# Ordering the columns of an FP8 adjacency matrix by source block, so that ScalarE writes runs of eight bytes

## The chip, the cores and the metric

The kernel runs on one core of a Trainium2 chip. The metric is the time of one execution on the device in microseconds (us), and the text compares medians of such times. The core has five engines that run side by side: TensorE (PE in the profile, with its weight loads as PEld), VectorE (DVE), ScalarE (ACT), GpSimd (POOL) and SyncE (SP), which here only issues transfers.

## What is computed

Two graph layers over 6250 nodes of 64 features and 200,000 edges, sorted by their destination. The first is a relational layer, the second consists of two mean aggregations ("SAGE") over the same edges:

```python
h = jnp.maximum(_layernorm(x, axis=-1), 0.0)
msg = einsum('ebo,eb->eo', einsum('ei,bio->ebo', h[src], weight), w_comp[etype]) * edge_weight[:, None]
x = x + relu(segment_sum(msg, dst) + bias)                      # layer 0

h = jnp.maximum(_layernorm(x, axis=-1), 0.0)
def sage(x): return segment_sum(x[src], dst) / max(count, 1) @ W_l + b_l + x @ W_r
x = x + sage(relu(sage(h)))                                     # layer 1
```

## The kernel before

The aggregations of layer 1 are made dense. While layer 0 gathers its rows, the kernel also counts the edges into an adjacency matrix A of FP8 numbers, and layer 1 then multiplies by A on TensorE.

Layer 0 is a loop of 49 steps (`STEPS`) with 8 groups (`U`) in each, 392 groups in all. A group is 4 tiles of 128 edges. For each group GpSimd issues 4 indirect transfers (`gather_group`, line 580), which fetch 128 rows each of the normalised features into `rows`. VectorE builds one-hots of the destinations (`hot`, line 1082) and weighs them (`wts`, line 942), TensorE multiplies (`products`, line 1336), and VectorE adds the result into `acc` (`add_sums`, line 1063). There are 8 buffers of rows, so the gather of a group waits for the products of the group eight before it and for the indices that ScalarE copies after them (`copy_idx`, line 627):

```python
pool.wait_ge(ready, it * U + (GROUPS * max(k - 1, 0) + u + 1))
pool.wait_ge(mm_done, it * U + (GROUPS * k + u + 1))
```

Both counters have a head start of 8.

The adjacency counts go by windows, two in each group (`WPS` = 16 in a step). A window is 8 destination nodes (`WD`) by all sources. For it VectorE writes three pairs of one-hots: `row_hot` (line 1031, the source's place within its block of 128) and `col_hot` (line 1045, destination and source block together, 392 columns = 8 nodes x 49 blocks). TensorE multiplies them (`window`, line 1319) into a PSUM bank of 128 x 392 counts. ScalarE reads the bank twice: line 701 writes it as FP8 into `a_half`, the half-matrix of 64 destinations, whose layout is half, block, destination; line 704 sums what lies above 16, a check. Two PSUM banks and two sets of one-hots alternate: the next-but-one window waits for line 704, and the next-but-one one-hots for the window product.

When 64 destinations are full, SyncE stores the half-matrix into `a_dram`. The loop also carries the end of layer 0 for one block of nodes in each step and a part of the first dense pass (`early_sums`, line 1369). After the loop a sum of `faults` decides whether the dense passes may be used; they load chunks of `a_dram` and multiply (line 1447).

The column of an edge is found by comparing a key with a row of numbers, `iota_q`. The key of an edge is 49 times its destination plus its source block, less the window's base. Each engine runs its own instruction stream in the order in which it is written, and semaphores tie the streams together.

Of the kernel before, what the change touches and what calls it, by code (L numbers as in the profile page):

```python
# [6 lines left out]
def gnn_kernel(nc, x, src, dst, etype, weight_e, w_basis, w_comp, bias,  # L7
# [20 lines left out]
    f32, bf16, i32, u32 = mybir.dt.float32, mybir.dt.bfloat16, mybir.dt.int32, mybir.dt.uint32  # L28
    f16, f8 = mybir.dt.float16, mybir.dt.float8e4
    ALU, ACT, AX = mybir.AluOpType, mybir.ActivationFunctionType, mybir.AxisListType.X  # L30

    P = 128
# [16 lines left out]
    TALL = BLK * P  # L49
    NBLK = -(-N // P)  # L50
# [8 lines left out]
    WD = 8  # L59
    WCOL = WD * NBLK  # L60
    WVIS = 3
    WPS = 2 * U
    NW = WPS * STEPS
    WP, WC = 112, NW // 112
    HW = WPS // 2
# [23 lines left out]
    with ExitStack() as ctx:  # L89
        def sb(name, shape, dt):  # L90
            return ctx.enter_context(nc.sbuf_tensor(name, shape, dt))
# [19 lines left out]
        arena_coef = sb("arena_coef", [P, (STEPS + 1) * ST * NB], f32)  # L111
# [23 lines left out]
        def in_arena_win(n, dt):  # L135
# [4 lines left out]
        iota_l = sb("iota_l", [P, P], f16)  # L140
# [7 lines left out]
        a_half = edge_rows_f[:, :, :, :].rearrange("p a b e -> p (a b e)")[:, 0:NBLK * HDST // 2].bitcast(f8).rearrange(  # L148
            "p (h b d) -> p h b d", h=2, b=NBLK)
# [26 lines left out]
        scratch = arena_coef[:, 2 * TALL:3 * TALL]  # L176
        wbase_i = arena_coef[:, 3 * TALL:3 * TALL + NW].bitcast(i32)
        iota_w_i = arena_coef[:, 3 * TALL + NW:3 * TALL + NW + WCOL].bitcast(i32)
        tile_high = arena_win[:, NW:NW + TALL]
        shift_i = arena_rows[:, a_words - XMAX:a_words].bitcast(i32)  # L180
        rows_flat = rows[:, :, :, :].rearrange("p u t d -> p (u t d)")
# [80 lines left out]
        pool_consts = sem("pool_consts")  # L262
# [104 lines left out]
        a_buf = [arena[:, 0:a_words].bitcast(f8).rearrange("p (h n) -> p h n", h=CH)  # L367
                 for arena in (arena_coef, arena_cols, acc[:, 0, :])]
        BUF2 = [(FULLC - n) % NBUF for n in range(NBUF)]
        POOL_CONSTS = 17  # L370

        def late_from(c):

# [5 lines left out]
        def _(sp):  # L379
# [3 lines left out]
            for dram, tile, s in ((dst, dst_rows, s_dst), (src, src_rows, s_src), (weight_e, wgt_rows, s_wgt)):  # L383
# [9 lines left out]
                         etype.rearrange("(a b) -> a b", a=16)).then_inc(types_stored, 16)  # L393
            sp.wait_ge(pool_consts, POOL_CONSTS)
            sp.dma_start(types_dram[E:(STEPS + 2) * ST * SUB].rearrange("(a b) -> a b", a=64),
# [141 lines left out]
        def _(pool):  # L537
# [7 lines left out]
            pool.iota(shift_i[:, :], [[-WIN, XMAX]], base=-WIN, channel_multiplier=0).then_inc(pool_consts, 1)  # L545
            pool.iota(thr_i[:, :], [[WD, WC]], base=0, channel_multiplier=WD * WC).then_inc(pool_consts, 1)
            pool.iota(wbase_i[:, :], [[WCOL, NW]], base=0, channel_multiplier=0).then_inc(pool_consts, 1)
            pool.iota(iota_w_i[:, :], [[1, WCOL]], base=0, channel_multiplier=0).then_inc(pool_consts, 1)
            pool.memset(ident[:, :], 0.0).then_inc(pool_consts, 1)
            pool.memset(from_parts[:, :], 0.0).then_inc(pool_consts, 1)  # L550
            pool.wait_ge(pool_consts, 13)
            pool.affine_select(out=ident[:, :], in_=ident[:, :], compare_op=ALU.not_equal, fill=1.0, base=0,
                               pattern=[[-1, P]], channel_multiplier=1).then_inc(pool_consts, 1)

# [45 lines left out]
        def _(act):  # L600
# [44 lines left out]
            act.dma_start(tables[0].rearrange("(p j) d -> p j d", p=XP), xc[0:XP, :, :]).then_inc(table_stored, 16)  # L645
            act.wait_ge(pool_consts, POOL_CONSTS)

# [32 lines left out]
            with act.Fori(0, STEPS) as it:  # L680
                for u in range(U):
                    if u == 2:
                        copy_early(it * 2, it, 1)
                    if u == 6:
                        copy_early(it * 2 + 1, it, 0)
                    if u == 2:
                        blk_deviation(it, 0, bass.ds(act.snap(blk, min_val=0, max_val=NBLK - 2), 1))
                    if u == 4:
                        blk_transposed(it, 0)
                    for j in range(2):  # L690
                        s = 2 * u + j
                        act.wait_ge(win_mm, it * WPS + (s + 3))
                        if s == 0:
                            act.wait_ge(early_mm, it * 2 + 1)
                        if s == HW:
                            act.wait_ge(early_mm, it * 2 + 2)
                        if s % HW == 0:
                            act.wait_ge(a_stored[s // HW], it * 16 + 16)
                        act.sem_inc(copies_begun, 1)
                        win = ps[:, 3 + j, 0:WCOL]  # L700
                        act.activation(a_half[:, s // HW, :, (s % HW) * WD:(s % HW + 1) * WD].rearrange("p b d -> p d b"),  # L701
                                       win.rearrange("p (d b) -> p d b", b=NBLK), ACT.Copy, saturate=True)
                        act.wait_ge(win_read, it * WPS + (s + 2))
                        act.activation(above[:, :], win, ACT.Relu, bias=neg_exact[:, 0:1],  # L704
                                       accum_out=above_sum[:, bass.ds(it * WPS + s, 1)]).then_inc(win_read, 1)

                    act.wait_ge(mm_done, it * U + (U + u + 1))
                    copy_idx((it + 1) * ST + u * TPG, u, idx_ready)
                act.reg_mov(blk, blk_next)
                act.reg_mov(blk_next, it)  # L710
# [53 lines left out]
        def _(dve):  # L764
# [74 lines left out]

            dve.wait_ge(pool_consts, POOL_CONSTS)  # L840
            link(dve.tensor_copy(thr[:, 0, :], thr_i[:, :]))
# [14 lines left out]
            dve.tensor_copy(iota[:, :], iota_i[:, :])  # L856
            dve.tensor_copy(shift[:, :], shift_i[:, :])
            dve.tensor_copy(wbase[:, :], wbase_i[:, :])
            dve.tensor_copy(iota_l[:, :], iota_w_i[:, 0:P])
            dve.tensor_copy(iota_q[:, :], iota_w_i[:, :])  # L860
            link(dve.tensor_single_scalar(rel_i[:, :], rel_i[:, :], NR - 1, ALU.bitwise_and))
            link(dve.tensor_copy(rel_of_p[:, :], rel_i[:, :]))
# [750 lines left out]
```

## Time and profile before

| | |
|---|---|
| median of 3 runs | 2517.1 us (2513.47, 2517.1, 2528.23) |
| span of the profiled execution | 2527.2 us (10.1 above the median; the slowest of the three runs is 2528.23) |
| busy: PE, DVE, ACT, POOL | 1765.5, 1589.7, 1887.4, 1610.6 us |
| line 701 (FP8 copy) | 784 of 1883 ns on ACT |
| line 580 (gathers) | 1568 of 1016 ns on POOL |

No time outside the span is listed for the profiled execution; the three times are runs of the same kernel. Busy time is what an engine spent in instructions. It does not say whether anyone waited for that engine, so the rows below also show what each engine waited for, and stretches in order of time.

### The profile page before, as it was taken

Reading aid. Unit: us, or ns where it says so; the run is one execution under the profiler, and the core shown is the slowest. Engines: PE = TensorE matmul, PEld = TensorE weight load, DVE = VectorE, ACT = ScalarE, POOL = GpSimd, SP = SyncE. Lnnn points to the kernel's source line nnn. Section 1 sums busy time; section 2 is a strip of 40 time slices with the busy share of each in tenths; the row PEclk is TensorE's granted clock in tenths of the full one; section 3 lists DMA queues with packets and bytes.
Section 4 is the critical chain, followed back from the end, with each engine's and each line's share of the span. In section 5 each row is a group of like instructions: output and inputs, shape, how many; then the busy total and the mean of one; then the engine's idle time right before and its main releaser. Section 6 shows DMA issues by size and latency. Waiting matters only on the chain.

```text
span 2527.2 us, 65157 instructions
## 1 busy us (share of the span) xinstructions
PE 1765.5 (70%) x16490; PEld 1158.3 (46%) x16491; DVE 1589.7 (63%) x7261; ACT 1887.4 (75%) x3221; POOL 1610.6 (64%) x1598
## 2 busy tenths in 40 slices
PE   1467767676766776676777766776667776577899
PEld 0244445444544544444444544444444444454565
DVE  6677777767776677777776777766767676211100
ACT  3499899998988898989898899888988889100000
POOL 2777777777777777777777777777777777000000
PEclk8577676766676677767666677766766676567899
DMA  5322222222222222222222222222222223334374
GB/s 148 92 65 58 65 64 65 60 62 60 62 60 60 57 65 56 64 57 64 57 64 56 57 64 65 56 65 56 64 56 58 56 64 55 82 98 156 122 284 177
DMA packets 296943, 195.47 MB, mean 77 GB/s; under 512 B 178254, under 2 KB 243190, under 8 KB 296410
## 3 DMA queue, kind: packets, MB, share of 16 engines
q1 hardware_dynamic: 238164, 135.87, 18.8%
q0 software_dynamic: 50512, 52.28, 11.1%
q10 hardware_dynamic: 8000, 5.00, 0.7%
q14 instruction: 252, 2.06, 0.3%
q8 instruction: 15, 0.25, 0.0%
HBM read 144.97 MB, written 48.81 MB: 77 GB/s over the span
## 4 chain that ended last, share of the span: by engine, by line
POOL 44%; issue 19%; PE 17%; DMA 7%; ACT 4%; DVE 4%; SPq 3%; DVEq 1%; POOLq 1%; ACTq 0%
POOL rows L580 44%; PE ps L1447 7%; PE ps L1319 5%; ACT arena_win L704 3%; DMA arena_cols<-a_dram 2%; PE ps L1369 2%; DMA arena_coef<-a_dram 2%; PE ps L1336 2%; SPq L492 2%; DMA rows<-table,idx 2%; DVE arena_win L1045 1%; DVE arena_win L1031 1%; PE ps L1457 1%; DMA acc<-a_dram 1%; SPq L387 1%
## 5 line engine op out<-in xcount | busy, mean ns | idle before, releaser
L580 POOL DMA_INDIRECT rows<-table,idx x1568 | 1592.5, 1016 | 483.5 <-issue 476.1
L701 ACT ACTIVATE edge_rows_f<-ps 128x392 fp8e4<-128x392 f32 x784 | 1476.2, 1883 | 246.3 <-PE ps L1319 245.4
L1319 PE MATMUL ps<-arena_win 128*128 128x392 bf16 x2352 | 752.3, 447 | 242.1 <-ACT arena_win L704 157.2
L1031 DVE TENSOR_SCALAR arena_win<-iota_l,keys 128x128 bf16<-128x128 f16 x2352 | 466.2, 270 | 351.8 <-PE ps L1319 346.8
L1045 DVE TENSOR_SCALAR arena_win<-iota_q,key_rel 128x392 bf16<-128x392 f16 x2352 | 672.7, 329 | 0.0
L704 ACT ACTIVATE arena_win<-ps,neg_exact 128x392 bf16<-128x392 f32 x784 | 645.7, 824 | 0.0
L1336 PE MATMUL ps<-wts,rows 128*64 128x48 f32 x6272 | 362.5, 276 | 290.2 <-DMA rows<-table,idx 249.5
L1336 PEld LDWEIGHTS ps<-wts,rows 128*64 128x64 f32 x6272 | 311.7, 187 | 493.0 <-issue 407.5
L1319 PEld LDWEIGHTS ps<-arena_win 128*128 128x128 bf16 x2352 | 209.2, 116 | 459.5 <-ACT arena_win L704 273.2
L1369 PEld LDWEIGHTS ps<-edge_rows_f,arena_rows 128*97 128x97 bf16 x4802 | 344.6, 163 | 30.8 <-issue 13.5
L1369 PE MATMUL ps<-edge_rows_f,arena_rows 128*97 128x64 fp8e4 x4802 | 339.5, 238 | 0.0
L942 DVE TENSOR_TENSOR wts<-hot,arena_coef 128x384 f32<-128x384 f32 x392 | 214.5, 547 | 0.0
L704 ACT ACTIVATION_READ_ACCUMULATOR arena_win<-ps,neg_exact x784 | 153.8, 196 | 0.0
L725 ACT ACTIVATE acc<-ps 32x512 f32<-32x512 f32 (+1 forms) x13 | 7.3, 562 | 182.7 <-PE ps L1474 182.7
L924 DVE TENSOR_SCALAR types_hot<-types,rel_of_p 128x1024 bf16<-128x1024 int32 x50 | 38.7, 774 | 153.5 <-issue 149.7
L721 ACT ACTIVATE acc<-ps 97x512 f32<-97x512 f32 (+1 forms) x26 | 14.9, 573 | 159.7 <-PE ps L1447 159.7
L1309 PE MATMUL ps<-comp_parts,types_hot 128*128 128x16 bf16 x1200 | 40.2, 175 | 123.3 <-DVE types_hot L924 123.0
L1309 PEld LDWEIGHTS ps<-comp_parts,types_hot 128*128 128x128 bf16 x1200 | 35.8, 104 | 154.9 <-issue 154.9
L1082 DVE TENSOR_TENSOR hot<-iota,arena_cols 128x96 f32<-128x96 f32 x392 | 97.4, 248 | 0.0
L1246 DVE TENSOR_TENSOR node_rows_a<-ps,recip_cnt 128x256 f32 (+1 forms) x13 | 5.3, 409 | 123.3 <-PE ps L1457 123.3
L1225 DVE TENSOR_SCALAR recip_cnt<-ps 128x4 f32 (+1 forms) x13 | 2.1, 162 | 127.4 <-PE ps L1460 121.9
L627 ACT ACTIVATE idx<-arena_cols 128x4 int32 (+1 forms) x400 | 80.6, 203 | 0.0
(175 smaller groups left out, 1245.3 us busy)
## 6 DMA issues: line engine op xcount, KB each, us to landing
a_dram<-edge_rows_f SPq DMA_DIRECT2D x101, 392.0 KB
types<-types_dram SPq DMA_DIRECT2D x204, 128.0 KB
rows<-table,idx POOLq DMA_INDIRECT x1568
keys<-keys_dram SPq DMA_DIRECT2D x784, 3.0 KB
arena_cols<-a_dram SPq DMA_DIRECT2D x4, 3136.0 KB, 10.4
acc<-a_dram SPq DMA_DIRECT2D x4, 3136.0 KB, 11.5
arena_coef<-a_dram SPq DMA_DIRECT2D x4, 3136.0 KB, 10.3
arena_coef<-a_dram SPq DMA_DIRECT2D x1, 2496.0 KB, 26.2
```

What stands on the lines that cost most here:

```text
L580: pool.indirect_dma_start(rows[:, u, t, :], None, tables[k], bass.IndirectOffsetOnAxis(ap=idx[:, u, t:t + 1].bitcast(u32), axis=0),).then_ ...
L627: act.activation(idx[:, u, :], src_cols[:, bass.ds(tile0, TPG)], ACT.Copy).then_inc(ready, 1)
L701: act.activation(a_half[:, s // HW, :, (s % HW) * WD:(s % HW + 1) * WD].rearrange("p b d -> p d b"), win.rearrange("p (d b) -> p d b", b=N ...
L704: act.activation(above[:, :], win, ACT.Relu, bias=neg_exact[:, 0:1], accum_out=above_sum[:, bass.ds(it * WPS + s, 1)]).then_inc(win_read, 1)
L942: return dve.tensor_tensor(into, hots.unsqueeze(2).to_broadcast([P, TPG, NB, WIN]), cf.unsqueeze(3).to_broadcast([P, TPG, NB, WIN]), ALU.mult)
L1031: dve.tensor_scalar(row_hot[:, j, v, :], iota_l[:, :], keys[:, 2 * u + j, v, 1:2], None, ALU.is_equal)
L1045: ins = dve.tensor_scalar(col_hot[:, j, v, :], iota_q[:, :], key_rel[:, u % 2, j, v:v + 1], None, ALU.is_equal)
L1082: dve.tensor_tensor(hot[:, u % 2, :, :], iota_w, rel.unsqueeze(2).to_broadcast([P, TPG, WIN]), ALU.is_equal).then_inc(onehot_ready if k == ...
L1319: ins = pe.matmul(ps[:, 3 + j, 0:WCOL], row_hot[:, j, v, :], col_hot[:, j, v, :], start=v == 0, stop=v == WVIS - 1)
L1336: ins = pe.matmul(ps[half * D:(half + 1) * D, slot, 0:2 * WIN], rows[:, u, t, :], weights[:, t, 2 * half:2 * half + 2, :].rearrange("p b w ...
L1369: ins = pe.matmul(early_ps, parts1[:, b, :], a_half[:, h, b, :], start=b == 0, stop=b == NBLK - 1)
L1447: ins = pe.matmul(ps[0:H3W, bank, 0:halves * HDST], parts[:, b, :], a_buf[buf][:, 0:halves, b * HDST:(b + 1) * HDST], start=q == 0, stop=q ...
```

## The change

The 392 columns of a window change their order. Before, a column was destination x 49 + block; now it is block x 8 + destination. `iota_q` carries the numbers in this order (the values 0, 49, 98, ..., 343, 1, 50, ...), so the same keys pick the new columns. The copy on ScalarE then reads the PSUM bank in order, as before, and writes for each block the 8 neighbouring bytes of its 8 destinations, where it wrote for each destination 49 bytes that stood 64 apart. The bytes of `a_half` are the same in the same places. The row 0 to 127 for `iota_l`, which was the first part of the same numbers, gets an iota of its own.

```diff
+        iota_l_i = arena_coef[:, 3 * TALL + NW + WCOL:3 * TALL + NW + WCOL + P].bitcast(i32)
...
-        POOL_CONSTS = 17
+        POOL_CONSTS = 18
...
-            pool.iota(iota_w_i[:, :], [[1, WCOL]], base=0, channel_multiplier=0).then_inc(pool_consts, 1)
+            pool.iota(iota_l_i[:, :], [[1, P]], base=0, channel_multiplier=0).then_inc(pool_consts, 1)
+            pool.iota(iota_w_i[:, :], [[1, NBLK], [NBLK, WD]], base=0, channel_multiplier=0).then_inc(pool_consts, 1)
...
-            pool.wait_ge(pool_consts, 13)
+            pool.wait_ge(pool_consts, 14)
...
-                        act.activation(a_half[:, s // HW, :, (s % HW) * WD:(s % HW + 1) * WD].rearrange("p b d -> p d b"),
-                                       win.rearrange("p (d b) -> p d b", b=NBLK), ACT.Copy, saturate=True)
+                        act.activation(a_half[:, s // HW, :, (s % HW) * WD:(s % HW + 1) * WD],
+                                       win.rearrange("p (b d) -> p b d", d=WD), ACT.Copy, saturate=True)
...
-            dve.tensor_copy(iota_l[:, :], iota_w_i[:, 0:P])
+            dve.tensor_copy(iota_l[:, :], iota_l_i[:, :])
```

Line numbers after the added lines grow by one, and from line 549 on by two.

The streams of the engines keep their instructions and their order, but for one added iota at the start of GpSimd's. Before, from the iota of the window bases to the first gathers (`arena_coef` holds the numbers, `key_rows` lies in `arena_rows`):

```order
L547 IOTA arena_coef 128x784
L548 IOTA arena_coef 128x392
L549 MEMSET ident 128x128
L550 MEMSET from_parts 97x33
L552 AFFINE_SELECT ident<-ident 128x128
```

And after the change, in the same place:

```order
L548 IOTA arena_coef 128x784
L549 IOTA arena_coef 128x128
L550 IOTA arena_coef 128x392
L551 MEMSET ident 128x128
L552 MEMSET from_parts 97x33
L554 AFFINE_SELECT ident<-ident 128x128
```

The iota of 128 columns is new, and all that follows on GpSimd stands one place later.

In the loop on ScalarE, a group before (the shape is that of the written pattern: partitions, then 8 destinations, then 49 blocks):

```order
L701 ACTIVATE edge_rows_f<-ps 128x8x49
L704 ISA
L704 ACTIVATE arena_win,above_sum<-ps,neg_exact 128x392
L707 ISA
L627 ISA
L627 ACTIVATE idx<-arena_cols 128x4
```

And after, the same group:

```order
L703 ACTIVATE edge_rows_f<-ps 128x49x8
L706 ISA
L706 ACTIVATE arena_win,above_sum<-ps,neg_exact 128x392
L709 ISA
L629 ISA
L629 ACTIVATE idx<-arena_cols 128x4
```

Nothing moved here; the inner run of the first instruction is 8 where it was 49.

## Rows read from the trace of the kernel before

**Rows 1.** The page: span, busy time by engine, slices of ACT.

```profile
span 2527.2 us, 65157 instructions
...
PE 1765.5 (70%) x16490; PEld 1158.3 (46%) x16491; DVE 1589.7 (63%) x7261; ACT 1887.4 (75%) x3221; POOL 1610.6 (64%) x1598
...
ACT  3499899998988898989898899888988889100000
```

**Rows 2.** Groups on ACT by form: count | busy us, mean ns | idle before.

```profile
L701 ACT ACTIVATE edge_rows_f<-ps 128x392 fp8e4<-128x392 f32 x784 | 1476.2, 1883 | 246.3 <-PE ps L1319 245.4
L704 ACT ACTIVATE arena_win<-ps,neg_exact 128x392 bf16<-128x392 f32 x784 | 645.7, 824 | 0.0
...
L623 ACT ACTIVATE arena_cols<-ps 128x512 f32<-128x512 f32 x6 | 3.4, 598 | 15.8 <-PE ps L1297 15.8
...
L623 ACT ACTIVATE arena_cols<-ps 128x128 f32<-128x128 f32 x2 | 0.6, 283 | 0.0
```

**Rows 3.** Groups on POOL: the gathers.

```profile
L580 POOL DMA_INDIRECT rows<-table,idx x1568 | 1592.5, 1016 | 483.5 <-issue 476.1 <-ACT idx L627 6.7 <-PE ps L1336 0.6
```

**Rows 4.** Order of time from 1602 us: start, duration, engine, line; idle before in brackets.

```profile
1602.23 0.95 POOL L580 DMA_INDIRECT rows<-table,idx  x1 [0.30 <-issue]
...
1603.41 0.55 DVE L942 TENSOR_TENSOR wts<-hot,arena_coef 128x384 f32<-128x384 f32 x1
1603.48 1.29 POOL L580 DMA_INDIRECT rows<-table,idx  x1 [0.30 <-issue]
```

**Rows 5.** Order of time: the first gather and TensorE's first products.

```profile
73.83 0.96 POOL L580 DMA_INDIRECT rows<-table,idx  x1 [5.66 <-issue]
...
97.52 1.10 PE L1336 MATMUL ps<-wts,rows 128*64 128x48 f32 x16
```

**Rows 6.** Waits of PE, 90 to 420 us, then 1400 to 1730: total, times, longest.

```profile
PE ps L1319 <- ACT arena_win L704: 63.2, 54, 2.8
...
PE ps L1336 <- DMA rows<-table,idx: 44.5, 33, 2.7
PE ps L1319 <- ACT arena_win L704: 20.7, 18, 2.8
```

**Rows 7.** Waits of ACT, 90 to 420 us.

```profile
ACT edge_rows_f L701 <- PE ps L1319: 58.1, 15, 37.1
```

**Rows 8.** Busy time by stretch: PE, PEld, DVE, ACT, POOL, clock, DMA share, GB/s.

```profile
2163.00:2528.00 365.00, 295.61 (x1463) 192.22 (x1463) 52.14 (x183) 22.20 (x39) 0.00 (x0) 0.83 0.46 156
```

**Rows 9.** Order of time at the loop's end.

```profile
2143.23 0.94 POOL L580 DMA_INDIRECT rows<-table,idx  x1 [0.30 <-issue]
...
2148.66 1.10 PE L1336 MATMUL ps<-wts,rows 128*64 128x48 f32 x16 [3.58 <-DMA rows<-table,idx]
...
2150.97 1.87 ACT L701 ACTIVATE edge_rows_f<-ps 128x392 fp8e4<-128x392 f32 x1 [3.00 <-PE ps L1319]
2152.36 0.81 ACT L704 ACTIVATE arena_win<-ps,neg_exact 128x392 bf16<-128x392 f32 x1
...
2153.29 0.97 DVE L1133 TENSOR_REDUCE faults<-above_sum 128x1 f32<-128x784 f32 x1 [2.55 <-ACT arena_win L704]
```

**Rows 10.** Order of time at the start: constants on POOL.

```profile
2.50 0.45 POOL L548 IOTA arena_coef<- 128x392 int32 x1
...
4.48 5.34 POOL L563 MEMSET acc<- 128x6296 f32 x1
...
57.05 1.17 POOL L568 DMA_INDIRECT arena_rows<-keys_dram,tile_cnt_i  x1 [47.22 <-DVEq L854]
```

**Rows 11.** Line 580 by itself: minimum, median, maximum in ns.

```profile
L580 POOL DMA_INDIRECT rows<-table,idx x1568: 941/947/2282, 73.8 to 2143.2; - x196
```

**Rows 12.** Groups on POOL in three stretches: 90:420, 1730:2060, 1960:2140 us.

```profile
L580 POOL DMA_INDIRECT rows<-table,idx x254 | 254.1, 1000 | 77.4 <-issue 75.3 <-ACT idx L627 1.5 <-PE ps L1336 0.6
...
L580 POOL DMA_INDIRECT rows<-table,idx x249 | 255.8, 1027 | 75.9 <-issue 75.0 <-ACT idx L627 0.9
...
L580 POOL DMA_INDIRECT rows<-table,idx x135 | 140.2, 1039 | 41.2 <-issue 40.9 <-ACT idx L627 0.3
```

## The prediction

> **What bounds the kernel now.** The page comes first. ScalarE is the busiest engine, 75% of the span, and its slices read 9 or 8 until about 2150 us [rows 1]. Grouped by line, most of that is line 701: 784 copies of 1883 ns, 1476 of its 1887 us [rows 2]. Taken alone, these two views make ScalarE the bound. The reader should not stop there, because a busy share does not say who is waited for.
>
> GpSimd is the second view. Line 580 issues 1568 gathers of 1016 ns each, with 483.5 us idle in front of them, nearly all "issue" [rows 3]. That idle time is not waiting: in the order of time each gather follows the one before after 0.30 us [rows 4], and 483.5/1568 = 0.31 us. Gathers run from 73.83 us to 2144.17 us, and 1568 x (1.016 + 0.308) = 2076 us is that whole stretch, counting the 5.66 us ahead of the first gather. So GpSimd does nothing but gather for 82% of the span and never stops for anyone.
>
> Line 580 is also said to have been released 22 times by the index copies on ScalarE, 6.7 us in all [rows 3]: 0.30 us each, the ordinary gap, so they cost nothing. The code says why. A gather waits for the products and the index copy of the group eight before it, and eight groups of four gathers are 8 x 4 x 1.32 = 42 us. TensorE's first products start at 97.52 us [rows 5], 19 us after the fourth gather ended (73.83 + 3 x 1.25 + 0.95 = 78.5). This is the largest backlog, and less than half of 42.
>
> The waits of TensorE confirm it. From 90 to 420 us it waits 63.2 us for line 704 on ScalarE and no row names the gathers: ScalarE sets how fast the starting backlog is worked off. From 1400 to 1730 us the first row is the gathers, 44.5 us, with ScalarE at 20.7 [rows 6]: the backlog is gone and GpSimd leads. Even in the first stretch ScalarE waits 58.1 us for TensorE [rows 7].
>
> After 2163 us ScalarE is busy for only 22 of 365 us [rows 8], and line 701 is not executed: the dense passes do not see the change, since the half-matrix has the same bytes in the same places.
>
> **The change part by part.**
>
> *Line 701.* The read stays 392 consecutive PSUM words; the write becomes 49 runs of 8 bytes where it was 392 lone bytes 64 apart. No row shows runs of 8 bytes, so I bound it. Below: plain copies take 283 ns for 128 columns and 598 for 512 [rows 2], 0.82 ns a column, which gives 500 ns for 392. Above: 1883, nothing won. Between them I charge the excess (1883 - 500 = 1383 ns) by separate address, 3.53 ns each: 49 runs give 173 ns, so 0.67 us. That takes 784 x 1.21 = 949 us off ScalarE's 1887. The value matters little, because of where those microseconds lie: all but the last of the copies run beside the gathers, or the landing of the last one, which cover them. What the saving buys is an earlier window product on TensorE, earlier one-hots on VectorE, and then a longer wait for the next gather. If that cover were gone (GpSimd waiting for ScalarE), ScalarE's time would come off the span one for one.
>
> *The one copy on the path.* The last gather starts at 2143.23; products follow at 2148.66 and a window, then line 701 at 2150.97, line 704 at 2152.36 and the sum of faults at 2153.29 [rows 9]. From 701 to 704 it is 1.39 us, of which I take 1.0 us off (between 0 and 1.2).
>
> *The extra iota.* The 392-column iota takes 0.45 us [rows 10], the new one of 128 columns less. GpSimd then stands idle 47.22 us before line 568, waiting for VectorE, so it is hidden. The iota with two steps may take longer; the same 47 us cover it. The last constant is written at 4.48 + 5.34 = 9.82 us. Cost 0.
>
> *VectorE's and TensorE's work.* Same instructions, sizes and order; only the numbers in the 392 columns are permuted. Cost 0.
>
> *The gathers themselves.* This is the one term that can move the time. Their median is 947 ns [rows 11] and their mean 1016, so 1568 x 0.069 = 108 us are lost on GpSimd. The order of time shows to whom: the gather of 1603.48 took 1.29 us, and VectorE's line 942 had begun 0.07 us before it and ended at 1603.96; the gather before took 0.95 [rows 4]. A gather that meets such an instruction at the wrong moment loses up to 0.34 us, a chain of them more (the longest gather took 2282 ns). The change moves VectorE's one-hots in time, so it deals these meetings anew. The number of VectorE instructions that can meet a gather stays the same, and where the dealing already differed the mean hardly did: 1000 ns in the stretch where ScalarE held TensorE back, 1027 and 1039 in later ones [rows 12]. With the backlog worked off sooner, the first stretch should look like the later ones: 254 x 0.02 = 5 us lost. I take 0 for the rest, with bounds from the stretches: all at 1000 ns, 1568 x -0.016 = -25 us; all at 1039, +36 us.
>
> The Trainium skill, "SBUF — State Buffer", Who interferes with whom, states that a VectorE instruction with two SBUF inputs, or in a two-port mode, and a GpSimd access exclude each other, the later one standing still until the first is through, while TensorE and ScalarE wait for nobody. The trace agrees for line 942 (two SBUF inputs, 1.29 us against 0.947); by that rule a quicker ScalarE gives GpSimd nothing directly, and can harm it by bringing VectorE forward.
>
> **The sum.** 2527.2 - 1.0 + 0 (iota) + 5 (first stretch) = 2531 us for the profiled execution. Its span lies 10.1 us above the median of the three runs shown, 2517.1, and 1.0 below the slowest of them. The 5 us are smaller than the spread of those runs and are an average over few gathers, so I let them stand in the range and not in the middle: 2517.1 - 1.0 = 2516 us. About 0.5%, 12.6 us, is what a measurement of this kernel can tell from no change; that is 8 ns on each gather.
>
> **The rivals.**
>
> *Faster, because ScalarE is the bound after all.* For it: 75% busy, slices of 9, line 704 holding TensorE back. Against it: the gaps of 0.30 us. If it were so, the loop would fall to GpSimd's own floor, 1568 gathers at the median, -108 us: 2517 - 108 - 1 = 2408 us. Chance 4 in 100.
>
> *Faster, because the gathers meet less.* For it: the first stretch, 1000 ns. Against it: TensorE was then held by ScalarE, which the change undoes. Price at 1000 ns throughout: 2517 - 25 - 1 = 2491 us; it decides once 8 ns a gather are saved. Chance 16 in 100.
>
> *Slower, because VectorE is brought into step with the gathers.* One mechanism, at line 942 and the one-hot writes before it: freed of ScalarE, VectorE works off one group in a single run, released by the landing of a gather, so its phase against the running gathers is the same in each group. If line 942 then falls on the start of a gather as at 1603.41, each group pays 0.34 us. All 392 groups would pay 133 us; beyond what they pay already, I price the worse stretch: 1039 ns, 2517 + 36 - 1 = 2552 us. It decides from 37 extra meetings of 0.34 us, one group in ten. For it: 1000 ns going to 1039 as ScalarE ceased to hold TensorE. Against it: work that comes once in a step differs from group to group and breaks the pattern. Chance 20 in 100. The rule of the Trainium skill named above describes the same mechanism.
>
> *The copy does not get quicker,* because the cost belongs to each byte written and not to each address. For it: no row shows runs. Against it: the excess of 3.5 ns a column goes with the scattered write, as line 704, with the same read but a contiguous write, takes 824 ns [rows 2]. Time 2517 us, no change; 5 in 100, inside "same".
>
> **How the numbers follow.** Unchanged time holds 60 in 100 (55 with the quick copy, 5 without), faster 4 + 16 = 20, slower 20. Predicted is the likeliest, 2516 us. The range takes in the stretch bounds, from 2491 down a little for the gap between the three runs (2513.47 to 2528.23), up to 2552: 2488 to 2552. Outside it lie the first rival and a denser locking than the one priced.
>
> **What the profile after should show.** Line 701's successor near 0.7 us, ScalarE near 940 us busy and its waits for TensorE several times longer. Line 580's successor with the same gaps of 0.30 us, a mean of 1000 to 1040 ns and its last start near 2143 us. TensorE's waits for line 704 nearly gone, those for the gathers longer and present already before 420 us. The dense passes unchanged, some 365 us. The prediction is wrong if the gaps between gathers shrink or the loop ends more than 13 us earlier or later: the first would make ScalarE the hidden bound, the second would be the meetings of VectorE and GpSimd.

## The result, and the profile after

The changed kernel takes 2542.41 us (median of 5 runs, 2532.91 to 2549.46), the kernel before 2517.1 us (5 runs beside it, 2513.47 to 2528.23): a ratio of 1.0073 [1.0043, 1.0102]. The change makes the kernel slower by 0.7%. The profiled execution after is the median run; its span is 2540.6 us, 13.4 more than the span before, because the execution profiled before was one of the slowest of its kernel. The two traces therefore show 13.4 of the 25 us between the medians; a run of before nearer its median was not profiled. Every gather time below comes from one profiled execution of its kernel, and the runs of the kernel before in one session lie 15 to 28 us apart, which is 9 to 18 ns on each gather. A difference of that size between two means shows something only together with the medians of the runs. The lines from 549 on have moved by two: the copy is line 703, the gathers are line 582, `col_hot` is line 1047, the weighing of the one-hots (`wts`) line 944.

The page after, with the lines that answer to [rows 1]:

```profile
span 2540.6 us, 65158 instructions
...
PE 1715.4 (68%) x16490; PEld 1152.5 (45%) x16491; DVE 1574.6 (62%) x7261; ACT 983.7 (39%) x3221; POOL 1626.7 (64%) x1599
...
ACT  3244444444444444444444444444444444100000
```

Groups on ACT, with busy time and mean, then idle time before and its releaser ([rows 2] before):

```profile
L706 ACT ACTIVATE arena_win<-ps,neg_exact 128x392 bf16<-128x392 f32 x784 | 456.8, 583 | 0.0
L703 ACT ACTIVATE edge_rows_f<-ps 128x392 fp8e4<-128x392 f32 x784 | 388.5, 496 | 1137.6 <-PE ps L1321 1133.8
```

The change did what it says: the copy went from 1883 to 496 ns, which is the price of a copy with no scattered write, and the sum behind it from 824 to 583 ns (the two overlap in the trace, as the last section shows). ScalarE is busy for 904 us less and spends that time waiting for TensorE.

Groups on POOL over the whole execution, and the gathers by themselves (minimum, median, maximum), to be held against [rows 3, 11]:

```profile
L582 POOL DMA_INDIRECT rows<-table,idx x1568 | 1608.1, 1026 | 483.3 <-issue 460.7 <-ACT idx L629 21.3 <-PE ps L1338 1.2
```

```profile
L582 POOL DMA_INDIRECT rows<-table,idx x1568: 940/944/2418, 73.3 to 2158.1; - x196
```

The median gather is no longer than before, and the idle time between gathers is the same to 0.2 us. But the mean is 1026 ns where it was 1016: 1608.1 - 1592.5 = 15.6 us. That is the whole loss between the two traces. The first gather starts 0.6 us earlier, the last one ends 14.9 us later, and what follows it is 1.5 us shorter: 14.9 - 1.5 = 13.4 us, the difference of the spans.

Groups on POOL in the stretches 90:420, 1730:2060 and 1960:2140 us ([rows 12] before):

```profile
L582 POOL DMA_INDIRECT rows<-table,idx x245 | 255.7, 1044 | 74.7 <-issue 71.9 <-ACT idx L629 2.1 <-PE ps L1338 0.6
...
L582 POOL DMA_INDIRECT rows<-table,idx x248 | 255.4, 1030 | 75.6 <-issue 72.8 <-ACT idx L629 2.7
...
L582 POOL DMA_INDIRECT rows<-table,idx x137 | 140.3, 1024 | 41.8 <-issue 40.5 <-ACT idx L629 1.2
```

The first stretch went from 1000 to 1044 ns, the late ones from 1027 to 1030 and from 1039 down to 1024. Waits of PE from 90 to 420 us ([rows 6] before):

```profile
PE ps L1338 <- DMA rows<-table,idx: 69.9, 32, 3.7
...
PE ps L1321 <- ACT arena_win L706: 6.8, 9, 1.3
```

TensorE no longer waits for ScalarE there (6.8 us, was 63.2), and the gathers, which no row named in this stretch before, lead. What the quick copy won became a wait for the gathers, and the gathers became longer.

### The profile page after: what moved, and what is told of

It reads as the page before. It is cut to its first block, busy times and chain, and to the rows that moved or that the text cites. A ratio compares the mean times of both kernels' runs of the same rounds, so it can differ in the third digit from the quotient of the medians.

```text
span 2540.6 us, 65158 instructions
## 1 busy us (share of the span) xinstructions
PE 1715.4 (68%) x16490; PEld 1152.5 (45%) x16491; DVE 1574.6 (62%) x7261; ACT 983.7 (39%) x3221; POOL 1626.7 (64%) x1599
## 4 chain that ended last, share of the span: by engine, by line
POOL 40%; PE 20%; issue 18%; DMA 11%; DVE 5%; SPq 2%; DVEq 2%; ACT 1%; POOLq 1%; ACTq 0%
POOL rows L582 40%; PE ps L1449 7%; PE ps L1321 5%; DMA rows<-table,idx 5%; PE ps L1338 4%; PE ps L1371 2%; DMA arena_cols<-a_dram 2%; DMA arena_coef<-a_dram 2%; DVE arena_win L1047 2%; DMA acc<-a_dram 1%; DVE arena_win L1033 1%; ACT arena_win L706 1%; SPq L493 1%; PE ps L1459 1%; SPq L388 1%
## 5 line engine op out<-in xcount | busy, mean ns | idle before, releaser
L582 POOL DMA_INDIRECT rows<-table,idx x1568 | 1608.1, 1026 | 483.3 <-issue 460.7
L703 ACT ACTIVATE edge_rows_f<-ps 128x392 fp8e4<-128x392 f32 x784 | 388.5, 496 | 1137.6 <-PE ps L1321 1133.8
L1321 PE MATMUL ps<-arena_win 128*128 128x392 bf16 x2352 | 723.0, 434 | 117.6 <-DVE arena_win L1047 84.2
L1338 PE MATMUL ps<-wts,rows 128*64 128x48 f32 x6272 | 356.9, 273 | 460.7 <-DMA rows<-table,idx 399.7
L706 ACT ACTIVATE arena_win<-ps,neg_exact 128x392 bf16<-128x392 f32 x784 | 456.8, 583 | 0.0
L706 ACT ACTIVATION_READ_ACCUMULATOR arena_win<-ps,neg_exact x784 | 160.1, 204 | 0.0
L1065 DVE TENSOR_TENSOR acc<-acc,ps 128x48 f32 x393 | 75.5, 192 | 3.9 <-PE ps L1338 3.9
```

Source lines behind the costliest of these rows:

```text
L582: pool.indirect_dma_start(rows[:, u, t, :], None, tables[k], bass.IndirectOffsetOnAxis(ap=idx[:, u, t:t + 1].bitcast(u32), axis=0),).then_ ...
L1321: ins = pe.matmul(ps[:, 3 + j, 0:WCOL], row_hot[:, j, v, :], col_hot[:, j, v, :], start=v == 0, stop=v == WVIS - 1)
L1338: ins = pe.matmul(ps[half * D:(half + 1) * D, slot, 0:2 * WIN], rows[:, u, t, :], weights[:, t, 2 * half:2 * half + 2, :].rearrange("p b w ...
```

## The experiments

The theory after the result: GpSimd's gathers stay the bound, and they lose more time to VectorE's one-hot writing and weighing, which now falls at worse moments of a gather. The rivals: the new order of the columns, the extra iota or the manner of writing costs something of its own; or the loss is in the dense passes. Each experiment is given as its edit of the kernel named. Experiments 1 to 4 ran on one chip (the kernel before: 2527.4 us), 5 to 8 on another (2520.1 us), 9 to 12 on one chip in a third session (2530.42 us); every ratio is to the kernel before on the same chip.

### 1. The changed kernel with the slow copy

```diff
-                        act.activation(a_half[:, s // HW, :, (s % HW) * WD:(s % HW + 1) * WD],
-                                       win.rearrange("p (b d) -> p b d", d=WD), ACT.Copy, saturate=True)
+                        act.activation(a_half[:, s // HW, :, (s % HW) * WD:(s % HW + 1) * WD].rearrange("p b d -> p d b"),
+                                       win.rearrange("p (b d) -> p d b", d=WD), ACT.Copy, saturate=True)
```

> The new column order and the extra iota stay; the copy on ScalarE writes destination by destination again, single bytes 64 apart, and reads the bank with a step of 8 words. Theory A (the change frees VectorE from ScalarE's pace, and VectorE then meets more gathers on GpSimd): the copy takes 1.9 us again, the gathers fall back to a mean of 1005 to 1018 ns, with about 1000 from 90 to 420 us, and the time is that of before within 0.4%, 2510 to 2527 us. Rival B (the order of the numbers, the extra iota or their places cost the time, not ScalarE's pace): 2532 to 2550 us as after the change, gathers at 1020 ns or more.

Measured: 2533.56 us, ratio 1.0023 [1.0006, 1.004], copy 1885 ns. The mean gather is 1014 ns:

```profile
L582 POOL DMA_INDIRECT rows<-table,idx x1568 | 1589.6, 1014 | 483.6 <-issue 476.3 <-ACT idx L629 7.0 <-PE ps L1338 0.3
```

The order of the columns and the extra iota stay in this kernel, and two thirds of the loss is gone. A rest of 0.2% remains, with an interval just above one. The mean gather and the ratio are as theory A said; the time in us is not (it lies in the rival's range of 2532 to 2550, on a chip whose kernel before took 2527.4), and neither is the stretch from 90 to 420 us, which should have gone back to about 1000 ns:

```profile
L582 POOL DMA_INDIRECT rows<-table,idx x250 | 255.3, 1021 | 76.2 <-issue 74.1 <-ACT idx L629 2.1
```

TensorE waits for ScalarE there again (47.6 us), and the gathers are still 21 ns longer than in the same stretch of before.

### 2. The kernel before with a fast copy

The copy writes its 392 bytes in one run. The counts land in other places of the half-matrix, so the dense passes read other counts; the time of the loop is what is compared.

```diff
-                        act.activation(a_half[:, s // HW, :, (s % HW) * WD:(s % HW + 1) * WD].rearrange("p b d -> p d b"),
-                                       win.rearrange("p (d b) -> p d b", b=NBLK), ACT.Copy, saturate=True)
+                        act.activation(a_half[:, s // HW, :, :].rearrange("p b d -> p (b d)")[:, (s % HW) * WCOL:(s % HW + 1) * WCOL],
+                                       win, ACT.Copy, saturate=True)
```

> The kernel before, with its old column order, but the copy on ScalarE writes the 392 bytes in one run, which puts them in the wrong places of the half-matrix (the adjacency matrix is then a permuted one; all sizes and orders stay). Theory A: a copy of about 0.5 us is all it takes to lose time, 2530 to 2550 us, gathers at 1020 ns or more and above 1030 from 90 to 420 us. Rival B: 2510 to 2527 us as before.

Measured: 2558.04 us, ratio 1.0123 [1.01, 1.0147], copy 496 ns:

```profile
L580 POOL DMA_INDIRECT rows<-table,idx x1568 | 1623.0, 1035 | 483.5 <-issue 462.8 <-ACT idx L627 20.4 <-PE ps L1336 0.3
```

A fast copy alone costs time, with the old columns and the old constants: 30.6 us, some 8 us more than the theory's range allowed, and the gathers alone grew by 1623.0 - 1592.5 = 30.5 us. Why it costs more here than in the changed kernel is not shown. The two kernels with the fast copy have gathers of 1026 and 1035 ns, the two with the slow one 1016 and 1014.

### 3 and 4. The numbers of col_hot in PSUM, after and before

VectorE compares a row of 392 numbers (`iota_q`, in SBUF) with a key. Here the numbers are copied once at the start into a PSUM bank that the loop leaves free and read from there:

```diff
+        iota_p = ps[:, 2, 512 - WCOL // 2:512].bitcast(f16)
...
+            link(dve.tensor_copy(ps[:, 2, 512 - WCOL // 2:512], iota_q[:, :].bitcast(f32)))
...
-                    ins = dve.tensor_scalar(col_hot[:, j, v, :], iota_q[:, :], key_rel[:, u % 2, j, v:v + 1], None,
+                    ins = dve.tensor_scalar(col_hot[:, j, v, :], iota_p, key_rel[:, u % 2, j, v:v + 1], None,
```

> The changed kernel, with the row of 392 numbers that VectorE's line 1047 reads kept in PSUM instead of SBUF. Theory A: the instruction then leaves GpSimd alone, and what it costs the gathers now, 94 of 128 us by the instruction that overlaps a slow gather first, goes: gathers at a mean of 960 to 985 ns, time 2440 to 2490 us, if VectorE (62% busy) bears some 0.1 us more for each of 2352. Rival C (a slow gather waits for something else, the transfers or the loop's other queues): gathers stay at 1020 ns or more and the time at 2540 or above.

> The same placement of the numbers in PSUM, in the kernel before. Theory A: the gathers fall as in the run beside it, to 960 to 985 ns, and the two differ by less than 8 us (18 us now), since what told them apart were the meetings. Rival B or C: the difference of about 18 us stays.

Measured: the changed kernel 2465.79 us, ratio 0.9764 [0.9739, 0.979]; the kernel before 2463.77 us, 0.9754 [0.9726, 0.9782]. The gathers fall to 974 and 961 ns, though VectorE's operation itself got longer. Groups on DVE and on POOL of the changed kernel with the edit:

```profile
L1049 DVE TENSOR_SCALAR arena_win<-ps,key_rel 128x392 bf16<-128x392 f16 x2352 | 861.5, 408 | 0.0
```

```profile
L583 POOL DMA_INDIRECT rows<-table,idx x1568 | 1527.7, 974 | 483.4 <-issue 455.0 <-ACT idx L630 25.3 <-PE ps L1340 3.0
```

An operation 81 ns longer (327 before the edit) makes the kernel 2.4% faster, so it is where VectorE reads, not how long it works, that holds the gathers. The kernel before has the shorter gathers (1507.3 us in sum against 1527.7) and yet the same time. The reason stands at the loop's end: its last gather ends at 2059.1 us, but ScalarE's last copy starts at 2082.27. In that kernel ScalarE sets the end of the loop, though no gather waits for it yet (idle time 483.4 us as before). This is taken up in 12. Groups on POOL of the kernel before with the edit:

```profile
L581 POOL DMA_INDIRECT rows<-table,idx x1568 | 1507.3, 961 | 483.4 <-issue 451.0 <-ACT idx L628 27.5 <-PE ps L1338 4.9
```

### 5 and 6. The numbers of row_hot in PSUM as well

```diff
+        iota_r = ps[:, 2, 512 - WCOL // 2 - P // 2:512 - WCOL // 2].bitcast(f16)
...
+            link(dve.tensor_copy(ps[:, 2, 512 - WCOL // 2 - P // 2:512 - WCOL // 2], iota_l[:, :].bitcast(f32)))
...
-                    dve.tensor_scalar(row_hot[:, j, v, :], iota_l[:, :], keys[:, 2 * u + j, v, 1:2], None,
+                    dve.tensor_scalar(row_hot[:, j, v, :], iota_r, keys[:, 2 * u + j, v, 1:2], None,
```

> The changed kernel; both rows of numbers, that of col_hot and that of row_hot, are read from PSUM. Theory (VectorE's one-hots read from SBUF hold GpSimd's gathers up): the mean gather goes from 974 ns (numbers of col_hot alone in PSUM) to 950 to 965 ns, so the loop loses 1568 x 0.009 to 0.024 = 14 to 38 us, 2425 to 2452 us, if row_hot's longer operation (263 ns, plus some 80 as col_hot had, x 2352 = 190 us more on VectorE, which is then some 90% busy in the loop) lies beside the gathers. Rival (VectorE becomes the bound of the loop): the gathers get shorter still, but wait for products; 2460 to 2520 us.

> The kernel before; both rows of numbers are read from PSUM. ScalarE is 91% busy there with the numbers of col_hot alone. Theory (GpSimd's gathers are the bound, ScalarE and VectorE are near it): mean gather 945 to 962 ns, but ScalarE's 4.7 us per group and VectorE's longer operations alternate through the two banks, so the time is over that of the changed kernel with the same edit by 5 to 40 us. Rival (ScalarE's time is hidden at this pace too): the same time as the changed kernel with the edit, within 5 us.

Measured: after 2484.06 us, ratio 0.9862 [0.9834, 0.989], gathers 986 ns; before 2465.12 us, 0.978 [0.9757, 0.9803], gathers 976 ns. Both expectations miss, theory and rival. The time of 5 lies in its rival's range, but its mechanism did not come: the gathers got longer than in 3 and 4, not shorter, and did not wait either (their gaps stay at 0.30 us), so `row_hot` was not what held them. Sorting the 1568 gathers of each trace by which VectorE row lies over them tells more. The excess of the gathers over 945 ns with a weighing over them is 31.4 us in experiment 3 and 55.6 us here; of those with neither a weighing nor a `types_hot` row over them but a `col_hot` row, 5.2 and 3.6 us. The same weighings met the gathers at worse moments. This pointed to the weighing, which 9 to 12 test.

### 7. Every other copy slow

The changed kernel, with the slow copy of experiment 1 for the first window of each group (`if j == 0`) and the fast one for the second.

> The changed kernel, but the copy of the first window of each group writes destination by destination (1885 ns), that of the second in runs of 8 bytes (496 ns). Theory (what counts is when ScalarE sets the banks free, and so when VectorE's one-hots begin within a gather): between the two kernels, ratio to the kernel before 1.002 to 1.007, mean gather 1014 to 1026 ns. Rival (it takes a full ScalarE to hold VectorE back, and any slack lets it go): as the changed kernel, 1.006 to 1.010, 1024 to 1030 ns.

Measured: 2522.65 us, ratio 1.0018 [1.0, 1.0036], gathers 1016 ns. Half of the slowness brings back nearly all of the time. The gathers are in the theory's range, the ratio a hair below it, and both are well outside the rival's.

### 8. ScalarE kept busy without a scattered write

```diff
+        spare = sb("spare", [P, 2, 3, 352], f8)
...
+                        for n in range(3):
+                            act.activation(spare[:, j, n, :], win[:, 0:352], ACT.Copy, saturate=True)
```

> The changed kernel with three more copies of 352 columns of each bank into bytes that nobody reads, in one run each, so that ScalarE takes some 496 + 3 x 460 = 1.9 us before the sum of a window, as before the change, without a scattered write. Theory (ScalarE's pace holds VectorE's one-hots back): as the change with the slow copy, ratio to the kernel before 0.998 to 1.004, mean gather 1008 to 1018 ns. Rival (the manner of writing itself matters, through the memory's ports): as the changed kernel, ratio 1.006 to 1.012, mean gather 1024 to 1035 ns.

Measured: 2499.99 us, ratio 0.9922 [0.9894, 0.9949]. Groups on POOL, then on ACT:

```profile
L583 POOL DMA_INDIRECT rows<-table,idx x1568 | 1585.5, 1011 | 483.4 <-issue 471.8 <-ACT idx L630 10.7 <-PE ps L1341 0.9
```

```profile
L707 ACT ACTIVATE spare<-ps 128x352 fp8e4<-128x352 f32 x2352 | 942.4, 504 | 0.0
```

2352 useless copies, 942 us of ScalarE's time, make the changed kernel 1.5% faster (0.9922 against 1.0073). The gathers came out as the theory said, the ratio below both ranges. Part of it is as the theory says: 1011 ns instead of 1026, 1608.1 - 1585.5 = 22.6 us of gathers. The other part was not foreseen and lies after the loop: from the last gather's end it is 361.3 us to the end of the span, and 381.5 us in the changed kernel. There SyncE's issues of the chunk loads are each shorter by a tenth or more. Order of time on SP, the first issue that takes long, after the change and then in this kernel:

```profile
2176.66 12.80 SPq L493 DMA_DIRECT2D acc<-a_dram  x1
```

```profile
2155.52 11.45 SPq L494 DMA_DIRECT2D acc<-a_dram  x1
```

The added tile moves what lies behind it in SBUF. Whether that is the cause was not tried. For the question here only the loop counts: a slow ScalarE, however its time is spent, gives the short gathers back.

### 9 and 10. The weighing reads PSUM, after and before

The weighing multiplies `hot` with the coefficients, both in SBUF. Here layer 0's `hot` is written to PSUM and read from there; `col_hot`'s numbers stay in SBUF.

```diff
+        hot_p = ps[:, 2, 4 * WIN:4 * WIN + 2 * TPG * WIN].rearrange("p (s t w) -> p s t w", s=2, t=TPG)
...
-                        dve.tensor_tensor(hot[:, u % 2, :, :], iota_w, rel.unsqueeze(2).to_broadcast([P, TPG, WIN]),
+                        hots = hot_p if k == 0 else hot
+                        dve.tensor_tensor(hots[:, u % 2, :, :], iota_w, rel.unsqueeze(2).to_broadcast([P, TPG, WIN]),
...
-                            weigh(wts[:, u % 2, :, :, :], hot[:, u % 2, :, :], cf).then_inc(wts_ready, 1)
+                            weigh(wts[:, u % 2, :, :, :], hots[:, u % 2, :, :], cf).then_inc(wts_ready, 1)
```

> The changed kernel; the one-hots that the weighing reads (hot) stand in PSUM, the numbers of col_hot in SBUF as in the change. Theory (it is the weighing, with two operands in SBUF, that the change brings into step with the gathers, and col_hot's share is the same before and after): the gathers lose 60 to 82 us, mean 974 to 990 ns, 2462 to 2485 us, and within 8 us of the kernel before with the same edit. Rival (col_hot alone holds them, and the weighing only lies in the same gathers): mean 1015 to 1030 ns, 2520 to 2545 us, and the distance to the kernel before stays at 10 to 25 us.

> The kernel before; the one-hots that the weighing reads stand in PSUM. Theory (the weighing): the gathers lose 45 to 65 us, mean 975 to 990 ns, 2455 to 2482 us. Rival (col_hot alone): mean 1005 to 1020 ns, 2505 to 2525 us.

Measured: after 2504.91 us, ratio 0.9893 [0.9853, 0.9933], gathers 1001 ns; before 2495.95 us, 0.9855 [0.9818, 0.9892], 996 ns. Groups on POOL, after and before:

```profile
L583 POOL DMA_INDIRECT rows<-table,idx x1568 | 1569.0, 1001 | 483.3 <-issue 456.2 <-ACT idx L630 23.8 <-PE ps L1340 3.4
```

```profile
L581 POOL DMA_INDIRECT rows<-table,idx x1568 | 1562.5, 996 | 483.5 <-issue 474.9 <-ACT idx L628 5.8 <-PE ps L1338 2.7
```

The answer lies between theory and rival. The gathers lose 39 us less after and 30 us less before, where the theory said 60 to 82 and 45 to 65. The distance between the two kernels shrinks from 15.6 us of gathers to 6.5 (1569.0 against 1562.5) and does not vanish. Weighing and `col_hot` both hold gathers, and each takes over a part when the other is gone.

### 11 and 12. Both, after and before

The edits of 3 and 9 together.

> The changed kernel; the one-hots of the weighing and the numbers of col_hot stand in PSUM. Theory (these two hold up nearly all; types_hot, some 9 us, is left): mean gather 950 to 960 ns, 2425 to 2445 us. Rival (VectorE, 85% busy with col_hot's longer operation alone, becomes the bound of the loop): 2450 to 2475 us with gathers that wait.

> The kernel before; the one-hots of the weighing and the numbers of col_hot stand in PSUM. Theory (with gathers this short, ScalarE's copy of 1.88 us is the bound, which ended 20 us after the last gather with the numbers alone): 2450 to 2470 us, 10 to 40 us over the changed kernel with the same two edits. Rival (ScalarE still hides): the same as the changed kernel with them, within 5 us.

Measured: after 2432.11 us, ratio 0.961 [0.9575, 0.9645]; before 2460.68 us, 0.9724 [0.9689, 0.976]. Groups on POOL, of the changed kernel with both edits and of the kernel before with both:

```profile
L584 POOL DMA_INDIRECT rows<-table,idx x1568 | 1494.2, 953 | 483.3 <-issue 460.2 <-ACT idx L631 20.1 <-PE ps L1342 3.1
```

```profile
L582 POOL DMA_INDIRECT rows<-table,idx x1568 | 1495.2, 954 | 493.6 <-issue 460.8 <-ACT idx L629 26.2 <-PE ps L1340 6.6
```

The gathers are down to 953 and 954 ns in both kernels. So where VectorE reads these two operands was the cause of the difference between the kernels' gathers (1.0 us is left of 15.6), and of the 108 us that the gathers lost before 9 are left (1494.2 - 1568 x 0.947). In the kernel before with both edits, GpSimd begins to wait (493.6 us of idle time, 19 gaps of 0.56 us or more, the longest 1.67), and ScalarE finishes last. Order of time at its loop's end, the last gather and then ScalarE's last copy:

```profile
2056.14 0.94 POOL L582 DMA_INDIRECT rows<-table,idx  x1 [0.30 <-issue]
```

```profile
2087.08 1.89 ACT L703 ACTIVATE edge_rows_f<-ps 128x392 fp8e4<-128x392 f32 x1
```

31 us pass between the two. In the changed kernel with both edits the last gather starts at 2045.14 and the last copy at 2052.53. Here, and only here, the change pays: 2460.68 - 2432.11 = 28.6 us. This is the fastest version, 3.9% below the kernel before.

The two places below show one such meeting. Order of time on POOL and DVE (idle before in brackets), first after the change, then in the changed kernel with both edits:

```profile
1527.75 0.54 DVE L944 TENSOR_TENSOR wts<-hot,arena_coef 128x384 f32<-128x384 f32 x1
1527.83 1.29 POOL L582 DMA_INDIRECT rows<-table,idx  x1 [0.30 <-issue]
```

```profile
1345.84 0.54 DVE L947 TENSOR_TENSOR wts<-ps,arena_coef 128x384 f32<-128x384 f32 x1
1345.95 0.95 POOL L584 DMA_INDIRECT rows<-table,idx  x1 [0.30 <-issue]
```

In both, a weighing starts some 0.1 us ahead of a gather and lasts 0.54 us. From SBUF the gather takes 1.29 us, from PSUM 0.95.

## Why the prediction was wrong

**What bounds the kernel: right.** The gathers are the bound, the gaps between them stayed at 0.30 us, and 904 us off ScalarE gave the span nothing. The first rival (ScalarE is the bound, 2408 us) is out for these two kernels. Experiment 12 shows where it would be right: with gathers of 954 ns ScalarE's 1.88 us copy does end last.

**Line 701: mis-sized, without effect.** I took 0.67 us, charging each separate address; it measured 0.496, the lower bound. ScalarE's busy time fell by 904 us where 949 were forecast, though the copy is shorter than forecast, because copy and sum overlap in the trace. Runs of 8 bytes cost nothing over one run of 392 (496 ns in experiment 2 too).

**The copy on the path, the iota, the dense passes: right.** 1.0 us was expected after the last gather; the stretch from its end to the end of the span is 1.5 us shorter. The last copy and what leads to the sum of faults:

```profile
2165.39 0.50 ACT L703 ACTIVATE edge_rows_f<-ps 128x392 fp8e4<-128x392 f32 x1 [4.15 <-PE ps L1321]
2165.79 0.58 ACT L706 ACTIVATE arena_win<-ps,neg_exact 128x392 bf16<-128x392 f32 x1
...
2166.49 0.97 DVE L1135 TENSOR_REDUCE faults<-above_sum 128x1 f32<-128x784 f32 x1 [1.33 <-ACT arena_win L706]
```

From copy to faults it is 1.10 us, where it was 2.32 [rows 9]. The extra iota took 0.23 us and the one with two steps 0.78, both in front of a wait of 46.14 us (47.22 before [rows 10]).

**"The gathers themselves": the step that failed.** The prediction gave 5 us to the first stretch, took "0 for the rest" and left even the 5 out of the middle. It measured 245 x 0.044 = 11 us in the first stretch and 15.6 us in all, so some 5 us in the rest. Its own sign of being wrong came: the last gather starts 14.9 us later, more than 13. The argument for 0 was that the number of instructions that can meet a gather stays the same, and that dealing the meetings anew hardly moves the mean. The number did stay the same; the moments did not. In each trace the 392 weighings can be sorted by where they start within a gather. Those that start 0.3 to 0.6 us into one make the difference. In the table, "lost" is what gathers took over 945 ns each:

| kernel | gathers with such a weighing | their mean, ns | lost by them, us | lost by all others, us |
|---|---|---|---|---|
| before | 153 | 1205 | 39.8 | 71.0 |
| experiment 1 (slow copy) | 154 | 1199 | 39.1 | 68.8 |
| experiment 7 (every other) | 152 | 1215 | 41.0 | 70.2 |
| experiment 8 (useless copies) | 167 | 1180 | 39.2 | 64.5 |
| after | 176 | 1310 | 64.2 | 62.2 |
| experiment 2 (fast copy) | 178 | 1351 | 72.2 | 69.0 |

With a ScalarE that is slow in any of three ways these gathers lose 39 to 41 us, with a fast one 64 and 72. In 171 of the 176 gathers after the change a `col_hot` operation is under way 0.12 us after the gather's start, and the weighing comes right behind it. The full loss takes both: after the change these gathers have a mean of 1310 ns, 1165 when the weighing reads PSUM (195 gathers, experiment 9), and 946 when `col_hot` does (51 gathers, experiment 3).

**The rival that came true** is the third, VectorE brought into step with the gathers, to which I gave 20 in 100. Its size was stated rightly (37 extra meetings of 0.34 us make 0.5%; gathers over 1.15 us went from 160 to 194), and its price, 1039 ns throughout, was too high for the time after the change (1026) and close for experiment 2 (1035). The moment that it named was the wrong one: weighings that start within 0.15 us ahead of a gather (as at 1603.41) went from 76 to 69. It named line 942 and the one-hots before it but priced line 942 alone; `col_hot` (line 1045 before), the last of those one-hots, holds more. Moving its operand won 80 us of gathers after the change (experiment 3), moving the weighing's 39 (experiment 9).

**The row read the wrong way.** In the stretch of 1000 ns [rows 12] TensorE waited for ScalarE. I assumed that, freed of ScalarE, the stretch would look like the later ones, some 20 ns longer. It became 44 ns longer, 1044 ns, more than any stretch of before, and 11 of the 15.6 us lie there. That the waiting made the gathers short there is not shown: with the slow copy of experiment 1 TensorE waits 47.6 us for ScalarE in this stretch and the gathers take 1021 ns. In experiment 2 the four stretches that cover 90 to 2060 us are at 1034 to 1039 ns. As a bound for the whole loop the 1039 ns held.

**What stays open.** Why work that starts earlier meets the gathers at worse moments is shown as a fact of this sequence, not derived. Experiments 5, 7 and 8 shifted the same work in other ways and gave 986, 1016 and 1011 ns, so no rule "slower is better" follows. The rest of 0.2% in experiment 1 and the shorter tail of experiment 8 are not explained.

## What to carry to other kernels

When an engine that is never waited for sets the end, speeding up another one is not worth zero by default: compare the median with the mean of the bound engine's instructions, because that gap is time that other engines take from it, and any shift in their timing deals it anew. Here the gap of 69 ns on 1568 gathers was 108 us, and reading two operands from PSUM instead of SBUF recovered nearly all of it, although it made VectorE's work longer. Speed up the covered engine after that, not before: the same change that lost 25 us here won 28.6 us once the gathers were freed. Which moments of the bound engine's work are open to a hold can be read from the trace by sorting its instructions by where the other engine's start in them.

## What the runs showed of the hardware that was not expected

- **A gather is open to a hold at two moments, and not to every operation at both.** Weighings hold a gather at its start alone. In experiment 3, where `col_hot` reads PSUM, gathers take 1270 ns on average if a weighing starts up to 0.15 us ahead of them (72), and 946 ns if one starts 0 to 0.3 us (77) or 0.3 to 0.6 us (51) into them. In experiment 9, with the weighing read from PSUM, those with one up to 0.15 us ahead have 943 ns (44). The start reaches a little into the gather: in experiment 5 the 53 gathers with a weighing in their first 0.1 us have 1337 ns. `types_hot`, one long operation of 0.78 us, holds at a second moment too: in experiment 11 gathers take 1319 ns if it starts 0.2 to 0.3 us ahead of them (10), 943 if it starts less than 0.1 us ahead of or into them (7), 1225 if it starts 0.3 to 0.4 us into them (5), and 943 to 945 again from 0.5 us on (16). The Trainium skill, "SBUF — State Buffer", Who interferes with whom, says that whichever side starts first keeps the port for its whole instruction; for these gathers the trace shows less than that. For an operation with two SBUF inputs, as the weighing, the section says it of GpSimd instructions that read SBUF only, a condition that the prediction left out; a hold at one moment fits that, but which accesses a gather makes when is not shown.
- **The hold goes both ways.** After the change 214 of the 2352 `col_hot` operations take over 380 ns, where the median is 313; 180 of them start 0.5 to 0.7 us into a gather. Read from PSUM (experiment 3), none takes more than 419.
- **A chain of one-hots holds a gather until the chain ends.** The longest gather after the change, in order of time on POOL and DVE:

```profile
111.57 0.77 DVE L1047 TENSOR_SCALAR arena_win<-iota_q,key_rel 128x392 bf16<-128x392 f16 x3
111.69 2.42 POOL L582 DMA_INDIRECT rows<-table,idx  x1 [0.30 <-issue]
112.26 0.54 DVE L944 TENSOR_TENSOR wts<-hot,arena_coef 128x384 f32<-128x384 f32 x1
...
112.73 0.57 DVE L1033 TENSOR_SCALAR arena_win<-iota_l,keys 128x128 bf16<-128x128 f16 x3
...
113.22 0.77 DVE L1047 TENSOR_SCALAR arena_win<-iota_q,key_rel 128x392 bf16<-128x392 f16 x3
```

  It ended at 114.11, 0.12 us after the second group of three `col_hot` operations had ended (113.99): two and a half times its normal length.
- **A PSUM operand frees the gather and costs little.** The 392-column comparison takes 408 ns from PSUM and 327 from SBUF, and then hardly holds a gather: in experiment 11 the 784 gathers that overlap one, and neither a weighing nor `types_hot`, lose 3.0 us in all. The Trainium skill, "VectorE: DVE Perf Modes", Why PSUM operands drop a tier, says that VectorE has a single read port to PSUM, so the mode with both read ports is closed to such an operand; the trace agrees in the longer operation, and the free gather fits a port that is not taken. The weighing, with 32-bit operands, takes the same 545 ns either way (546 from SBUF).
- **A scattered FP8 write seems to slow the next instruction, and does not end later for it.** The sum behind the copy took 824 ns after lone bytes 64 apart and 583 after runs of 8, with the same input and output. But the slow copy's sum begins 0.50 us before the copy's recorded end and ends 0.32 us after it; the fast copy's begins 0.10 us before and ends 0.48 us after. The pair together, from the copy's start to the sum's end, went from 2.21 to 0.97 us.
